# Two blocks in place of four in a two-layer graph network, with the nodes' factor loaded in the preparation

## The edit

Each stage's function no longer opens a block but returns its five engine functions (`Engines`). `run` puts two stages into one block: each engine runs the first stage's stream and then the second's. Where the end of a block had ordered them, an engine of the second stage waits for named semaphores of the first. `n_a` and one tile of zeros are kept for the whole kernel; `n_a` is loaded by ScalarE's queue in the preparation.

```diff
+def run(nc, a, b):
+    with nc.Block() as block:
+        @block.sync
+        def _(sp):
+            a.sync(sp)
+            b.sync(sp)
...
@@ build
-        prepare(nc, t, k, bank, wide)
-        edges0(nc, t, k, bank, wide)
-        edges1(nc, t, k, bank, wide)
-        nodes(nc, t, k, wide, other, [fore, mids])
+        keep("n_a", [P, NGROUPS, J])
+        keep("zero", [P, ZROWS * AGG0])
+        e1, scattered = edges1(nc, e1_ctx, t, k, bank, wide)
+        with ExitStack() as ctx:
+            prep, prepared = prepare(nc, ctx, t, k, bank, wide)
+            e0 = edges0(nc, ctx, t, k, bank, wide, prepared)
+            run(nc, prep, e0)
+        node = nodes(nc, nodes_ctx, t, k, wide, other, [fore, mids], scattered)
+        run(nc, e1, node)
@@ prepare, sync and gpsimd: the waits at the end are gone
-                for h in range(2):
-                    sp.wait_ge(s_zeroed[h], 16 * (NZ // 2))
-                for h in range(2):
-                    pool.wait_ge(s_got[h], 16 * (TILES // 2))
@@ prepare, scalar, after the loop of spread_dst
-                placed = [0]
+            placed = [32]
+            whole = (NGROUPS - 1) * J * P
+            act.dma_start(k["n_a"][:, 0:NGROUPS - 1, :],
+                          t["node_vec1"][0:whole, :].rearrange("(g p j) c -> p g (j c)", p=P, j=J)).then_inc(s_placed, 16)
+            act.dma_start(k["n_a"][:, NGROUPS - 1, :],
+                          t["node_vec1"][NODES - J * P:NODES, :].rearrange("(p j) c -> p (j c)", j=J)).then_inc(s_placed, 16)
             act.wait_ge(s_wv, 1)
...
+    prepared = {"same": (s_same, PAIRS), "weights": (s_wv, 1), "src": (s_src, 1), "turned": (s_turned, 2),
+                "a": [(s_got[h], 16 * (TILES // 2)) for h in range(2)], "cleared": [(s_zeroed[h], 16 * (NZ // 2)) for h in range(2)]}
@@ edges0
-                pool.memset(zero[:, :], 0.0).then_inc(s["z"], 1)
+            if first(q, 1):                              # scatter
+                for done, n in prepared["cleared"]:
+                    pool.wait_ge(done, n)
+        for n in ("turned", "same", "weights"):          # tensor, at its start
+            pe.wait_ge(*prepared[n])
+        act.wait_ge(*prepared["same"])                   # scalar, at its start
+        dve.wait_ge(*prepared["src"])                    # vector, at its start
+            if first(q, 1):                              # attributes
+                for done, n in prepared["a"]:
+                    dve.wait_ge(done, n)
@@ edges1, gpsimd: the wait at the end is gone
-                for n in ("sc0", "sc1"):
-                    pool.wait_ge(s[n], 32 * (PAIRS // 2))
+    scattered = {"agg1": [(s[n], 32 * (PAIRS // 2)) for n in ("sc0", "sc1")], "total0": (s["total0"], PAIRS),
+                 "msg": (s["msg"], PAIRS), "mid3T": (s["mid3T"], PAIRS)}
@@ nodes
-                sp.dma_start(a[:, 0:NGROUPS - 1, :], ...).then_inc(s["a"], 16)
-                sp.dma_start(a[:, NGROUPS - 1, :], ...).then_inc(s["a"], 16)
-                pool.wait_ge(s["a"], 32)
-                act.wait_ge(s["a"], 32)
-                dve.wait_ge(s["a"], 32)
+            if first(q, 1):                              # load1, the first load of agg1
+                for done, n in scattered["agg1"]:
+                    sp.wait_ge(done, n)
+        for n in ("msg", "mid3T"):                       # tensor, at its start
+            pe.wait_ge(*scattered[n])
+            if first(q, 1):                              # product0
+                pe.wait_ge(*scattered["total0"])
```

More of the change, by code:

```diff
@@ L1 @@
+from collections import namedtuple
 from contextlib import ExitStack
@@ L36 @@
 assert TILES % (2 * AT) == 0 and SPARE + 2 * P <= TABLE and NGROUPS % 2 == 0 and ROWS % ZROWS == 0
+Engines = namedtuple("Engines", "sync gpsimd tensor scalar vector")
 CHUNKS = {n: (n, 2 * n + VC, 2 * n + 2 * VC, 3 * n + VC, 4 * n + VC) for n in (FEAT, AGG1)}
@@ L118, in build @@
         keep("n1w", [P, 1056])
-        prepare(nc, t, k, bank, wide)
-        edges0(nc, t, k, bank, wide)
-        if t.get("stop") == 0:
-            return
-        edges1(nc, t, k, bank, wide)
-        if t.get("stop") == 1:
-            return
-        nodes(nc, t, k, wide, other, [fore, mids])
-def phase(nc):
-    ctx = ExitStack()
+        keep("n_a", [P, NGROUPS, J])
+        keep("zero", [P, ZROWS * AGG0])
+        e1_ctx = whole.enter_context(ExitStack())
+        nodes_ctx = whole.enter_context(ExitStack())
@@ new lines, in build, with _ @@
+        e1, scattered = edges1(nc, e1_ctx, t, k, bank, wide)
[11 more added lines that the diff above has]
+            b.sync(sp)
+        @block.gpsimd
+        def _(pool):
+            a.gpsimd(pool)
+            b.gpsimd(pool)
+        @block.tensor
+        def _(pe):
+            a.tensor(pe)
+            b.tensor(pe)
+        @block.scalar
+        def _(act):
+            a.scalar(act)
+            b.scalar(act)
+        @block.vector
+        def _(dve):
+            a.vector(dve)
+            b.vector(dve)
@@ L131, in phase @@
+def phase(nc, ctx):
     sb = lambda name, shape, dt=F32: ctx.enter_context(nc.sbuf_tensor(name, shape, dt))
     sem = lambda name: ctx.enter_context(nc.semaphore(name))
[L133 to L194, removed]
[L195 to L448 removed]
@@ new lines, in nodes, with first, last, part @@
+def nodes(nc, ctx, t, k, wide, other, free, scattered):
+    sb, sem = phase(nc, ctx)
+    x = sb("n_x", [P, 3, J, FEAT])
+    s0 = sb("n_s0", [P, 3, J, AGG0])
+    s1 = sb("n_s1", [P, 2, J, AGG1])
+    a = k["n_a"]
+    a2 = sb("n_a2", [P, NGROUPS, J])
+    half = sb("n_half", [P, 2 * J])
+    al = sb("n_al", [P, J])
+    b = sb("n_b", [P, 2, J, FEAT])
+    xT = sb("n_xT", [P, 5 * P])
+    y = sb("n_y", [P, 2, J, FEAT])
+    stats = sb("n_stats", [P, 2 * J, 6])
+    mv = sb("n_mv", [P, 2 * J, 3])
+    var = sb("n_var", [P, 2 * J])
+    away = sb("n_away", [P, 2 * J])
+    rstd = sb("n_rstd", [P, 2, 2 * J])
+    shift = sb("n_shift", [P, 2, 2 * J])
+    x1 = sb("n_x1", [P, 3, J, FEAT])
+    x1T = sb("n_x1T", [P, 5 * P])
+    gate = sb("n_gate", [P, J, 96])
+    ga = sb("n_ga", [P, 2, J, 96])
+    z = sb("n_z", [P, 2, J, FEAT])
+    res = sb("n_res", [P, 2, J, FEAT])
+    names = ("passed in0 in1 in2 s1in0 s1in1 xT xTc a2 al b y yf st mv var rstd shift x1 x1T x1Tc "
+             "pre gate ga m z res out0 out1").split()
+    s = {n: sem("n_" + n) for n in names}
+    turned = wide[:, :, :].rearrange("p b n -> p (b n)")
+    yp = other[:, :, 0:2 * FEAT]
+    pres = [pr[:, :, 0:2 * AGG1] for pr in free]
+    AHEAD = 3
+    def first(q, n):
+        return isinstance(q.g, int) and q.g < n
+    def last(q):
+        return isinstance(q.g, int) and q.g == NGROUPS - 1
+    def part(name, q):
+        v = t[name][NODES - J * P:NODES, :] if last(q) else t[name][bass.ds(q.g * (J * P), J * P), :]
+        return v.rearrange("(p j) c -> p (j c)", j=J)
+    def rows(v):
+        return v.rearrange("p j c -> p (j c)")
+    def per(v, q):
+        return v[:, bass.ds(q.g, 1), :].rearrange("p g j -> p (g j)")
+    def four(v):
+        return v.rearrange("p (b i) c -> p b i c", b=2)
+    def a1(q, j):
+        return a[:, bass.ds(q.g, 1), j:j + 1].rearrange("p g j -> p (g j)")
+    def span(q):
+        tail = isinstance(q.g, int) and q.g >= NGROUPS
+        return (J if first(q, AHEAD) else 0), (J if tail else 2 * J)
+    def plain(engine):
+        engine.sem_inc(s["passed"], 1)
+    def sync(sp):
+        def load(q):
+            if not first(q, 3):
+                sp.wait_ge(s["xT"], q.g - 2)
+                sp.wait_ge(s["b"], q.g - 2)
+            sp.dma_start(rows(x[:, q.h3, :, :]), part("x", q)).then_inc(s[f"in{q.h3}"], 16)
+            sp.dma_start(rows(s0[:, q.h3, :, :]), part("agg0", q)).then_inc(s[f"in{q.h3}"], 16)
+        def load1(q):
+            if first(q, 1):
+                for done, n in scattered["agg1"]:
+                    sp.wait_ge(done, n)
+            if not first(q, 2):
+                sp.wait_ge(s["pre"], q.g - 1)
+            sp.dma_start(rows(s1[:, q.h, :, :]), part("agg1", q)).then_inc(s[f"s1in{q.h}"], 16)
+        def store(q):
+            sp.wait_ge(s["res"], q.g + 1)
+            if last(q):
+                sp.wait_ge(s[f"out{1 - q.h}"], (q.u + q.h) * 16)
+            sp.dma_start(part("out", q), rows(res[:, q.h, :, :])).then_inc(s[f"out{q.h}"], 16)
+        passes(sp, NGROUPS, [(-1, store), (7, load), (4, load1)])
+        for n in ("out0", "out1"):
+            sp.wait_ge(s[n], 16 * (NGROUPS // 2))
+    def gpsimd(pool):
+        pool.memset(half[:, :], -0.5).then_inc(s["a2"], 1)
+        pool.wait_ge(s["a2"], 1)
+        pool.tensor_tensor(a2[:, :, :], a[:, :, :], a[:, :, :], ALU.mult).then_inc(s["a2"], 1)
+        pool.wait_ge(s["a2"], 2)
+        def gated(q):
+            pool.wait_ge(s["gate"], q.g + 1)
+            if not first(q, 2):
+                pool.wait_ge(s["m"], q.g - 1)
+            plain(pool)
```

(164 more changed lines are left out.)

1831 lines of the change are left out of this document (840 added, 991 removed).

## The program it belongs to

```python
a = node_vec1                                   # one factor for each node
# layer 0
f  = linear(x, Wl1_0, Wl1_1) * a                # scalars and vectors apart
w  = gelu(gelu(edge_attr_8 @ Wfc1) @ Wfc2) @ Wfc3
m  = products(w, f[src], edge_attr_4)           # mid0..mid3 of each edge
agg = segment_sum(m, dst)                       # by target node
out, alpha = linear(agg, Wl2) * a, agg_s @ Wa * a
x  = layernorm(x + linear(x, Wsc) * a + alpha * out)
# layer 1
h  = linear(x, lin1_ws, lin1_wv) * a
w  = silu(edge_attr_64 @ fc_w1) @ fc_w2
m  = products(w, h[src], edge_attr_4)           # five products, a cross product among them
pre = linear(x, sc_ws, sc_wv) * a + linear(segment_sum(m, dst), lin2) * a
x  = layernorm(x + concat(silu(pre_s[:64]), sigmoid(pre_s[64:]) * pre_v))
```

## Baseline

| what | value |
|---|---|
| time, median of 3 executions | 2934.45 us (2917.74 to 2941.52) |
| profiled execution: its own time / its span | 2943.26 us / 2941.4 us |
| busy: PE / PEld | 82% / 69% |
| busy: DVE / ACT / POOL | 78% / 60% / 81% |
| DMA | 521.97 MB in 401150 packets, mean 177 GB/s |
| mean granted TensorE clock | 0.977 |

### One profiled run, no edit

How to read it: one execution, slowest core, us unless ns; L and a number is a source line. 1 busy time by engine, 2 the same in 40 slices (tenths; PEclk the granted TensorE clock), 3 DMA queues, 4 the chain that set the end, 5 groups by cost and what they waited for, 6 DMA issues and landing times. The chain is left out here.

```text
span 2941.4 us, 68701 instructions
## 1 busy us (share of the span) xinstructions
PE 2419.9 (82%) x14998; PEld 2033.0 (69%) x14998; DVE 2286.4 (78%) x9604; ACT 1777.5 (60%) x4904; POOL 2378.5 (81%) x2231
## 2 busy tenths in 40 slices
PE   2321988788887588888888759999999999999997
PEld 1110767677776467777767648888888888888886
DVE  7980554455554599999999739999999999999998
ACT  1210544444443244444444439999999999999998
POOL 6776777777886588888888659999999999999997
PEclk9999999999999799999999979999999999999999
DMA  5880777778887355555555466666666666666664
GB/s 205 349 337 16 191 185 186 184 190 195 199 198 175 69 85 85 83 86 83 85 84 83 59 126 230 225 225 226 227 226 226 226 225 226 226 227 226 225 227 166
DMA packets 401150, 521.97 MB, mean 177 GB/s; under 512 B 174666, under 2 KB 256848, under 8 KB 401104
## 3 DMA queue, kind: packets, MB, share of 16 engines
q1 hardware_dynamic: 317936, 453.21, 46.4%
q0 software_dynamic: 81536, 67.80, 17.2%
q10 hardware_dynamic: 1632, 0.46, 0.1%
HBM read 263.43 MB, written 257.40 MB: 177 GB/s over the span
## 5 line engine op out<-in xcount | busy, mean ns | idle before, releaser
L1354 PE MATMUL pair<-n1w,n_x1T 128*128 128x192 f32 (+2 forms) x2352 | 406.2, 322 | 0.0
L1415 ACT ACTIVATE n_x<-n_y,n_shift,n_rstd 128x160 f32<-128x160 f32 x784 | 344.0, 509 | 96.7 <-POOL n_shift L1303 96.6
L574 POOL DMA_INDIRECT d_agg<-total,rows x196 | 313.5, 1600 | 109.6 <-issue 44.3
L920 POOL DMA_INDIRECT d_agg<-g_total,g_rows x196 | 316.9, 1617 | 88.3 <-issue 68.7
L1354 PE MATMUL pair<-n0w,n_xT 128*128 128x160 f32 (+3 forms) x2352 | 367.4, 306 | 2.5 <-ACT n_xT L1406 1.6
L1354 PEld LDWEIGHTS pair<-n1w,n_x1T 128*128 128x128 f32 x2352 | 348.8, 191 | 21.4
L1354 PEld LDWEIGHTS pair<-n0w,n_xT 128*128 128x128 f32 x2352 | 340.3, 192 | 13.9 <-ACT n_xT L1406 3.5
L1301 POOL TENSOR_TENSOR n_rstd<-n_var,n_half 128x8 f32<-128x8 f32 (+1 forms) x199 | 324.0, 1628 | 30.8 <-DVE n_var L1456 28.4
L1424 ACT ACTIVATE n_res<-n_z,n_shift,n_rstd 128x160 f32<-128x160 f32 x784 | 344.1, 512 | 2.8 <-POOL n_shift L1303 2.8
L1316 POOL TENSOR_TENSOR n_b<-n_b,n_x 128x640 f32<-128x640 f32 x196 | 302.6, 1544 | 15.4
L1377 PE MATMUL pair<-n_s,ident 128*128 128x384 f32 x784 | 285.4, 486 | 0.0
(11 more groups left out here) (197 smaller groups left out, 6515.9 us busy)
## 6 DMA issues: line engine op xcount, KB each, us to landing
d_agg<-zero SPq DMA_DIRECT2D x196, 384.0 KB
n_s<-d_agg SPq DMA_DIRECT2D x196, 384.0 KB, 4.1
d_agg<-zero SPq DMA_DIRECT2D x98, 644.0 KB
n_s<-d_agg SPq DMA_DIRECT2D x196, 322.0 KB, 3.5
n_x<-in_x SPq DMA_DIRECT2D x196, 320.0 KB, 3.0
out<-n_res SPq DMA_DIRECT2D x196, 320.0 KB, 2.2
d_ybase<-yb SPq DMA_DIRECT2D x98, 160.0 KB
g_yb<-d_ybase SPq DMA_DIRECT2D x98, 160.0 KB, 2.4
```

Source lines behind the costliest of these rows:

```text
L574: pool.indirect_dma_start(t["agg0"], at, total[:, q.h, j, :], None, compute_op=ALU.add).then_inc(s[f"sc{q.h}"], 16)
L920: pool.indirect_dma_start(t["agg1"], at, total[:, q.h, j, :], None, compute_op=ALU.add).then_inc(s[f"sc{q.h}"], 16)
L1354: return pe.matmul(o[:, d, c0:c0 + width], xTs[:, chunk * P:chunk * P + P], w[:, at:at + width], start=start, stop=stop, skip_group_check= ...
L1415: ins = act.activation(x1[:, q.h3, j, :], y[:, q.h, j, :], ACT.Identity, bias=shift[:, q.h, J + j:J + j + 1], scale=rstd[:, q.h, J + j:J + ...
```

## Expected

The prediction priced each seam by the engine starting the next stage: GpSimd at the first, VectorE, which paces the node stage, at the second. 2934.45 - 10.6 - 26 + 2 = 2900 us, range 2876 to 2924.

## On the chip

New time over old: 0.9873, so faster.

| | median (runs) | range |
|---|---|---|
| before | 2928.63 us (4) | 2917.74 to 2941.52 |
| changed | 2896.61 us (4) | 2890.05 to 2899.01 |

The kernel before has one execution more here (2922.81 us) than when the prediction was made, which brings its median from 2934.45 to 2928.63 us. The ratio worked out from all runs is 0.9873, with a 95% interval of 0.9841 to 0.9905: 37.2 us of 2928.63, between 28 and 47. The two medians of the table lie 32.0 us apart, inside that interval.

A forecast was written before the change was run, and what follows sets the result against it.

The forecast's parts named there:

- The first seam: Preparation to layer 0's edges: GpSimd's first gather follows at the usual step, about 270.5 instead of 281.04 us; 10.6 us saved.
- The second seam: Layer 1's edges to the nodes: VectorE starts the first node group near 1702 instead of 1728.20 us; 26 us saved.
- The reason given for the second seam: Nodes' start: with the factor already there, GpSimd's square starts at about 1696.5 instead of 1719.96 us, 23.5 us earlier.
- The cost of the moved load: Preparation, ScalarE's queue at about 204 us: the factor's load is expected hidden behind GpSimd's gathers, costing 0 to 5 us.
- The prediction's way to a slower kernel: Preparation: load stretches to some 100 us, ScalarE waits until 320, first edge stage starts 39 us later; 2947 us in all.
- The steady loops are unchanged: Loops inside the stages, away from the seams: claimed to stay as before, with no term in the sum.

## Review

### Why the prediction was right, and which of its terms were not what they seemed

The main cause of the gain is that two stages no longer wait for the end of a block: 37.3 us were taken from two seams, 10.58 at the first and 26.75 at the second, and the timed ratio of 0.9873 (0.9841 to 0.9905) is 37.2 us of 2928.63. That the two agree to a tenth is luck: the interval runs from 28 to 47 us, and the medians alone differ by 32.0. The forecast itself was 34.6 us less than 2934.45.

The first seam, between the preparation and layer 0's edges, was priced as GpSimd's gap between its last gather of the factor and its first gather of layer 0, 10.6 us, because GpSimd alone had work left. It measured 10.58: the next gather follows after 1.25 us, the usual step. About 0.5 us of the 10.58 is a tile of zeros that GpSimd no longer clears there (with it gone and the seam kept, the step was 11.27 and 11.33 us in two kernels, against 11.83); the rest is the block's end. With this seam alone merged the step was 1.25 us too, and the kernel took 2927.04 us against 2935.36, an interval (0.9935 to 1.0007) that agrees with 10.6 us but does not prove it; the trace does.

The second seam, between layer 1's edges and the nodes, was priced at 26 us by VectorE's start on the first group of nodes, behind GpSimd's sum; it measured 26.75, from 33.44 us after the start of layer 1's last scatter to 6.69.

The reason given for the second seam was wrong in one step. The prediction said that GpSimd's square of the factor starts early because the factor is already there, as if the load had to leave the nodes. With the blocks merged and the load put back at the head of the nodes, the seam took 6.70 us against 6.69: SyncE is through with layer 1's loads some 25 us before the last scatter, and the 14 to 15 us of issue fit in there. Moving the load while all blocks kept their ends took 15.75 us from the seam (33.44 to 17.69). The two parts of the change thus overlap: the merging takes 26.75 us from the seam with or without the move, and on top of the move it takes only 11.0. The merged seam does not hang on TensorE's clock: in five traces it was 6.69 or 6.70 us, at a granted clock of 0.50 (all at the level of 1.2 GHz), 0.68 and 0.77 alike, with TensorE idle throughout. In the three traces with the block's end kept the clock was 0.50 and VectorE waited for TensorE; how much of that wait is the clock's was not measured.

The cost of the moved load was put at 0 to 5 us, with 2 in the sum. It measured 0: the preparation's last gather started at 267.85 to 269.08 us in three traces with the load there, and at 268.50 to 269.23 in five without it. The prediction's way to a slower kernel, by which the load stretches to 100 us and holds ScalarE until 320, fell: the load held ScalarE's queue for 23.37 us, and ScalarE was free at 239.9 us. What the load does to transfers beside it shows in layer 1's tail, in three traces where it ran there: it took 16 to 17 us to land, and the scatters beside it landed 4.4 to 6.7 us after their issue (medians) against 3.4 to 3.6 without it. The Trainium skill, page "DMA: Bandwidth & Descriptors", section "Queues, rings and completion order", says that a DMA engine goes round the queues that have work, one packet at a time; by that rule a transfer beside a long load waits a little and not for all of it. The traces agree as far as they go: the scatters that were held longest had landed 2 to 4 us before the load had, and in the preparation, where the DMA share rose to 1.21 from 0.73, the gathers kept their step.

At its old place the load is not free either. In three traces with merged blocks and the load at the head of the nodes, layer 1's last eight scatters took 35.65, 34.50 and 32.92 us, against 28.0 to 29.2 in five traces in which it did not run beside them, and the longest wait for landing scatters in this stretch grew from 2.9 to 5.8 us. The whole time does not show these 4 to 7 us: 2898.12 us with the load put back and 2904.73 with it moved, side by side, with overlapping intervals (0.9841 to 0.9901 and 0.9854 to 0.9916). What the move of the load is worth in time beside the merging is therefore open, and the gain does not need it: with it left out the kernel took 0.9877 of the time before (0.9845 to 0.9910). By itself, with no block merged, it does gain: 0.9936 (0.9907 to 0.9965).

"The steady loops are unchanged" held in substance, but layer 0's loop, from its first scatter to its last, is not a constant. In the first pair of traces it was 8.28 us shorter after the change; with the load alone moved and no block merged it was shortest (641.9 us), and the full change itself had 653.4 and 665.3 us in two traces. So nothing makes these 8 us the change's, and the 44.1 us between the two profiled spans overstate it. The long loops are those in which ScalarE waits for layer 0's scatters to land, 6.9 us in all in the loop of 641.9 us and 51.5 in that of 665.3; why the scatters land later in some executions is open.

### What to carry to other kernels

Price a seam between stages by the engine that sets the start of the next stage: the gap in its own stream, from its last instruction before to its first after, less its usual step. Before moving a load out of a stage's head, look at when the issuing engine finishes the stage before; if it is done early, as here by 25 us for a load of 14 to 15, merging the streams hides the load from the next stage where it stands (what runs beside it may wait longer, here 4 to 7 us), and the gains of the two steps must not be added. When two profiled executions differ by more than the seams explain, cut both into stretches and look for one that varies without the change.

### What the runs showed of the hardware

The same load in runs of four floats held ScalarE's queue for 23.37 us beside the clearing of a table (DMA share 1.21), and SyncE's for 13.70 and 15.22 us in two kernels where it ran alone; GpSimd's gathers beside it kept their step, while GpSimd's scatters beside it, in layer 1's tail, waited up to 5.8 us for the pair before to land where they had waited 2.9. By the code each pair of scatters waits for the pair before, while the gathers run up to fourteen ahead; that this makes the difference was not tried by itself. And the loop of layer 0, with gathers and scatter-adds at random rows, took anything from 641.9 to 665.3 us in eight profiled executions in which its own code was the same.
